# Another order of the operations within a round, on all four engines, during the GRU

**Profiler page.** The page is one execution under the profiler, slowest core; times in us unless marked ns, Lnnn a source line. Parts: engine busy times, 40 slices in busy tenths (PEclk is TensorE's granted clock), DMA queues, the critical chain, the costliest instruction groups (busy, mean ns, idle before and its releaser), DMA issues. The chain is left out here.

```text
span 292.7 us, 7928 instructions; the slowest of 8 cores (281.3 to 292.7 us)
## 1 busy us (share of the span) xinstructions
PE 267.3 (91%) x2079; PEld 251.1 (86%) x2079; DVE 219.0 (75%) x1061; ACT 211.3 (72%) x763; POOL 95.1 (32%) x209
## 2 busy tenths in 40 slices
PE   3599999999999999999999995899899898985994
PEld 3499998999899999999998994898899798975883
DVE  2589999999899999998999864255555555575595
ACT  2479997998899999999988883465364564441873
POOL 4246344436446553444253121000000000031681
PEclk9999999999999999999999998799999999997999
DMA  5589100310200000000000000000000000000003
GB/s 124 154 203 259 28 3 2 83 26 15 65 2 2 2 3 2 1 3 0 3 1 3 0 3 1 0 2 2 13 9 0 11 11 4 16 6 3 1 0 82
DMA packets 18910, 8.44 MB, mean 29 GB/s; under 512 B 4373, under 2 KB 18856, under 8 KB 18856
## 3 DMA queue, kind: packets, MB, share of 16 engines
q1 hardware_dynamic: 18836, 7.81, 10.9%
q10 hardware_dynamic: 20, 0.00, 0.0%
HBM read 6.37 MB, written 1.05 MB: 25 GB/s over the span
## 5 line engine op out<-in xcount | busy, mean ns | idle before, releaser
L1178 PE MATMUL bank<-xa_s,w_t 128*128 128x128 f32 x384 | 69.1, 287 | 0.6 <-DVE pre_s L898 0.3
L1178 PEld LDWEIGHTS bank<-xa_s,w_t 128*128 128x128 f32 x384 | 57.6, 200 | 2.3 <-DVE pre_s L898 1.0
L512 POOL TENSOR_TENSOR zw_s<-z_s,w_s 128x128 f32<-128x128 f32 x64 | 29.3, 459 | 67.7 <-ACT z_s L617 67.5
L1178 PE MATMUL bank<-w_s,w_t 128*128 128x128 f32 x258 | 43.7, 292 | 0.0
L1178 PEld LDWEIGHTS bank<-w_s,w_t 128*128 128x128 f32 x258 | 33.8, 191 | 1.4 <-DVE w_s L912 0.2
L741 ACT ACTIVATE r<-bank 128x128 f32<-128x128 f32 x40 | 11.1, 278 | 32.3 <-PE bank L1178 32.3
L631 ACT ACTIVATE h_a<-x_res,rs_a 128x128 f32<-128x128 f32 x64 | 30.8, 482 | 3.8 <-DVE rs_a L865 3.8
L892 DVE SCALAR_TENSOR_TENSOR hn_s<-bank,bcol,r_s 128x128 f32<-128x128 f32 x64 | 22.3, 348 | 10.8 <-ACT r_s L608 6.6
L540 POOL TENSOR_TENSOR x_res<-x_res,h_own 128x256 f32<-128x256 f32 x4 | 2.9, 752 | 75.0 <-DMA h_own<-h_rows 75.0
L1178 PE MATMUL bank<-m_s,w_t 128*128 128x128 f32 x126 | 26.9, 295 | 0.1
L473 POOL TENSOR_TENSOR rs_a<-rs_a,mhalf 128x2 f32<-128x2 f32 x32 | 25.8, 805 | 2.5
(11 more groups left out here) (210 smaller groups left out, 756.1 us busy)
## 6 DMA issues: line engine op xcount, KB each, us to landing
x_res<-in_x_dram SPq DMA_DIRECT2D x15, 256.0 KB, 5.7
adj_s<-in_adj_dram SPq DMA_DIRECT2D x4, 128.0 KB, 4.6
adjn_scr<-low_s SPq DMA_DIRECT2D x1, 512.0 KB, 4.0
out_dram<-o_s SPq DMA_DIRECT2D x4, 128.0 KB, 2.6
h_own<-h_rows SPq DMA_DIRECT2D x24, 16.0 KB, 1.8
x_res<-in_x_dram SPq DMA_DIRECT2D x2, 128.0 KB, 2.6
w<-in_L_gnn_W_dram SPq DMA_DIRECT2D x2, 128.0 KB, 2.2
w_nat<-in_L_gnn_W_ih_dram SPq DMA_DIRECT2D x1, 192.0 KB, 3.2
```

The source lines that it names most:

```text
L512: g_.tensor_tensor(zw_s[:, :], z_s[:, :], w_s[:, t % 2, :], ALU.mult).then_inc(zo_done, 1)
L1178: return mm(out_, l, r, start=start, stop=True, skip_group_check=True)
```

**Starting point.**

| | before |
|---|---|
| median of 3 runs | 295.4 us (294.38 to 295.94) |
| profiled execution, its own time | 294.64 us |
| span of its slowest core, core 6 (all cores 281.3 to 292.7) | 292.7 us |
| PE, DVE, ACT, POOL busy, share of the span | 91%, 75%, 72%, 32% |
| granted TensorE clock of core 6 | 0.983 |

**Reference program.**

```python
def gru_cell(h, xin):
    gi = xin @ W_ih.T + b_ih
    gh = h @ W_hh.T + b_hh
    i_r, i_z, i_n = jnp.split(gi, 3, axis=-1)
    h_r, h_z, h_n = jnp.split(gh, 3, axis=-1)
    r = jax.nn.sigmoid(i_r + h_r)
    z = jax.nn.sigmoid(i_z + h_z)
    n = jnp.tanh(i_n + r * h_n)
    return (1.0 - z) * n + z * h

def step(W, inp):                       # x: 128x128, A: 128x128, W: 128x128
    x, A = inp                          # x is relu(layernorm(input))
    score = x @ pool_p / p_norm
    vals, idx = jax.lax.top_k(score, k)
    x_hat = x[idx] * jnp.tanh(vals)[:, None]
    W_new = gru_cell(W[-1], x_hat)[None]
    out = A @ (x @ W_new[-1])
    return (W_new, out)
_, outs = jax.lax.scan(step, W0, (x_seq, A_seq))
...
x = x + _L0_gnn_ref(h, adj, ...)        # the layer with the GRU
x = x + _L1_gnn_ref(h, adj, ...)        # a gated sweep over the nodes
x = x + _L2_gnn_ref(h, adj, ...)        # adj @ x and an MLP
x = x + _L3_gnn_ref(h, adj, ...)        # norm, adj, two weights, residual
```

**Modification.** The four lists are put in another order. The step functions, their lags, what they wait for and the number of their instructions stay as they are.

```diff
--- before.py
+++ after.py
@@ -530,9 +530,8 @@
                     g_.affine_select(out=low_s[:, g, :], in_=low_s[:, g, :], compare_op=ALU.is_ge, fill=0.0, base=0,
                                      pattern=[[-1, P]], channel_multiplier=1).then_inc(s_lowm, 1)
 
-            pipeline(T, [(GRU, gate_z), (GRU + 5, own(rstd_b)),
-                         (1, second(rstd_a)), (3, pool_norm), (0, clear_links),
-                         (0, mask_links), (0, mask_low), (0, fold_constants)])
+            pipeline(T, [(0, fold_constants), (GRU, gate_z), (0, mask_links), (1, second(rstd_a)), (GRU + 5, own(rstd_b)),
+                             (0, mask_low), (0, clear_links), (3, pool_norm)])
 
 
             pool.wait_ge(s_hown, 16 * (NBK - 1) * G)
@@ -725,9 +724,10 @@
                                  scale=beta_cols[:, 0:1], bias=beta_cols[:, 1:2]).then_inc(s_rows, 1)
 
             more = []
-            pipeline(ROUNDS, [(GRU, chain(sig_r)), (6, chain(tanh_score)), (GRU, chain(sig_z)), (GRU, chain(tanh_n)), (7, chain(copy_xa)), (4, chain(relu_a)),
-                             (1, chain_copies), (GRU + 1, own(copy_wn)), (GRU + 7, own(relu_b)), (0, first_lane), (GRU + LATE, but_last(copy_ht)), (GRU + 8, last(copy_ht)), (0, all_more),
-                             (6, copy_weights1), (0, copy_weights2), (0, prep_copies), (0, fold_weights)])
+            pipeline(ROUNDS, [(GRU, chain(sig_r)), (6, chain(tanh_score)), (GRU, chain(sig_z)), (GRU, chain(tanh_n)),
+                             (0, first_lane), (6, copy_weights1), (1, chain_copies), (4, chain(relu_a)), (0, prep_copies),
+                             (0, copy_weights2), (GRU + LATE, but_last(copy_ht)), (0, fold_weights), (GRU + 1, own(copy_wn)),
+                             (GRU + 8, last(copy_ht)), (0, all_more), (7, chain(copy_xa)), (GRU + 7, own(relu_b))])
 
 
             def next_gate_input(m, k, lane):
@@ -1006,12 +1006,11 @@
                     v.tensor_tensor(beta_cols[:, :], brel_col[:, :], bPrep[:, 2 * P:2 * P + 2], ALU.add).then_inc(s_fold, 1)
 
             more = []
-            pipeline(ROUNDS, [(GRU, chain(gate_n)), (2, chain(second(mean_rstd_a))), (GRU + 6, own(mean_rstd_b)), (GRU, chain(gate_n2)), (6, chain(rank)), (0, chain(stats_a)),
-                             (GRU, chain(new_m)), (1, chain(aggregate_a)), (GRU, chain(new_w)),
-                             (6, chain(picks)), (5, chain(score_a)),
-                             (GRU + 2, own(x1)), (GRU + 3, own(stats_b)), (GRU + 4, own(aggregate_b)),
-                             (2, pool_square), (7, biases), (0, biases1), (0, r_biases), (0, row_sums), (0, adj_eps), (0, scale_low), (0, link_flags),
-                             (0, more_sweeps), (0, fold_weights), (0, all_more)])
+            pipeline(ROUNDS, [(5, chain(score_a)), (GRU, chain(gate_n)), (1, chain(aggregate_a)), (GRU, chain(gate_n2)), (7, biases),
+                             (0, chain(stats_a)), (0, fold_weights), (6, chain(rank)), (GRU, chain(new_m)), (0, r_biases),
+                             (0, more_sweeps), (2, chain(second(mean_rstd_a))), (GRU, chain(new_w)), (0, adj_eps), (0, scale_low),
+                             (0, link_flags), (0, row_sums), (GRU + 4, own(aggregate_b)), (GRU + 2, own(x1)), (2, pool_square),
+                             (6, chain(picks)), (0, biases1), (0, all_more), (GRU + 3, own(stats_b)), (GRU + 6, own(mean_rstd_b))])
 
 
             def xp_sum(m, k, lane):
@@ -1365,11 +1364,11 @@
                     ins.then_inc(s_rows_ps, 1)
 
             more = []
-            pipeline(ROUNDS, [(GRU, chain(gru_state)), (GRU, chain(gru_state_w)), (GRU - 1, chain(gru_in_r)), (6, chain(spread)),
-                             (7, chain(pick_rows)), (1, prep_chains), (GRU - 1, chain(gru_in_z)), (GRU - 1, chain(gru_in_n)),
-                             (GRU + 1, own(turn_w)), (GRU + 2, own(layer0)), (GRU + LATE, but_last(turn_h)), (GRU + 8, last(turn_h)),
-                             (0, prep_turns), (0, count_chains), (0, fold_weights), (GRU - 1, chain(gru_kept)),
-                             (6, turn_weights1), (0, turn_weights2), (0, first_lane)])
+            pipeline(ROUNDS, [(GRU, chain(gru_state)), (0, turn_weights2), (GRU, chain(gru_state_w)), (1, prep_chains),
+                             (6, turn_weights1), (GRU + 1, own(turn_w)), (GRU + 2, own(layer0)), (0, count_chains), (0, prep_turns),
+                             (0, first_lane), (0, fold_weights), (6, chain(spread)), (GRU + 8, last(turn_h)), (7, chain(pick_rows)),
+                             (GRU - 1, chain(gru_in_r)), (GRU + LATE, but_last(turn_h)), (GRU - 1, chain(gru_in_n)),
+                             (GRU - 1, chain(gru_in_z)), (GRU - 1, chain(gru_kept))])
 
 
             def next_gate_input(m, k, lane):
```

**Outcome.** Run time went down by 1.3%.

The changed kernel takes 290.96 us (median of 4 runs, 289.83 to 292.42) against 295.04 us for the kernel before (4 runs, 294.38 to 295.94): the ratio is 0.9868, with a 95% interval of 0.9828 to 0.9907. That is 4.1 us less.

A forecast was written before the change was run, and what follows sets the result against it. The prediction took the GRU loop to be bounded by its own latency, with ScalarE's work close behind. It took 0.07 us from each of about 62 steps, 4.4 us, giving 291.0 us, range 286.0 to 295.5 us.

The forecast's parts named there:

- What bounds the GRU: GRU steps: one loop over ScalarE, VectorE and TensorE, bounded by its own latency; a good step takes 2.36 us.
- ScalarE's work is the next limit: GRU steps: ScalarE, busy 28.79 of 30 us, keeps its work, so at most 0.1 us a step can be had there.
- Nothing behind the GRU: Stages behind the GRU: no gain taken from them.
- The gap before pre_s: VectorE, hn_s to pre_s: 0.56 us falls to 0.38 us on every second step, 0.09 us on the mean.
- TensorE gives back little: TensorE's 0.28 us wait for the r gate gets filled, but input products waiting for pre_s still precede m_s's product.
- The rival way: Late xa_s copy, early picks or n product first push m_s's product by 0.07 us a step: about 299.5 us; slower 0.15.

**Why the prediction held, and which of its steps did not.**

**The time.** The prediction was 291.0 us, in a range of 286.0 to 295.5 us; the kernel took 290.96 us. That is closer than the reasoning earned: the term that carries the sum was too large, one that was put at next to nothing is as large as what is left of it, and the start was missing. (Its sum, 0.07 us for each of 62 steps, gives 4.3 us and not 4.4.)

**What bounds the GRU.** The prediction said that each step is a loop over ScalarE, VectorE and TensorE with a latency of some 2.36 us, with ScalarE's work close behind. The loop and its latency held: no step of either kernel is shorter than 2.35 us. The main cause of the gain is that VectorE and TensorE now reach the loop's operations with less side work ahead of them: the 63 steps took 159.96 us before and 156.46 us after (mean of the cores), 0.056 us a step, where 0.07 us was predicted. On core 6, where it is 0.061 us, 0.025 us are the distance from hn_s to pre_s on VectorE (0.414 to 0.389 us), and another 0.025 us the distance from m_s to its product on TensorE (0.403 to 0.378 us). 63 x 2.36 = 148.7 us would be the floor, so the change took 3.5 of 11.3 us. A good part of the gain is in few steps: three of the 63 gave 1.55 us of it (mean of the cores). That ScalarE's work is the next limit did not hold: although it was busy for 28.79 of 30 us, r started 0.53 us after TensorE's product of m_s in 54 of 61 steps, before and after.

**Nothing behind the GRU.** This held: 110.6 us before and 110.7 us after.

**The gap before pre_s was mis-sized.** The prediction took 0.09 us a step from VectorE's small operation rs_a, which stood between the two operations that make the input of tanh. It read one step in which they were 0.56 us apart, and took it for every second step; on core 6 they were more than 0.45 us apart in 13 of the 64. Over the steps the distance fell from 0.414 to 0.389 us, 0.025 us a step. With rs_a moved alone the gap closed just as much (0.386 us), the 63 steps shortened by 0.7 us and the kernel took 292.96 us (ratio 0.9928). So the mechanism is there and is worth less than a third of the term. Part of the closed gap turned into another wait: with VectorE's new list alone, the product of m_s came 0.416 us after m_s in place of 0.403 us.

**"TensorE gives back little" was wrong.** The prediction put nothing for it in its sum, since the input products of the n and z gates still lie ahead of the product of m_s. In the step it read, which at 2.36 us was already as short as any, there was nothing to gain (the product came 1.83 us after r). On the mean over the steps of core 6 it came 1.99 us after r before and 1.93 us in the changed kernel. What counts is the other work that stood between the gates' products and that of m_s in the steps that have some. With TensorE's new list the product came 0.378 to 0.381 us after m_s in each of the three profiled kernels that have it, and 0.403 to 0.416 us in the five that don't. A step of before, core 6, in which the core's own graph is worked on, and the same step after:

```profile
111.36 0.21 PEld L1317 LDWEIGHTS bank<-power,flag_t 128*128 128x128 bf16 x2
111.53 0.53 PEld L1178 LDWEIGHTS bank<-xa_s,w_t 128*128 128x128 f32 x4
111.71 0.28 DVE L905 TENSOR_TENSOR m_s<-omz_s,n_s 128x128 f32<-128x128 f32 x1
...
112.20 0.30 PEld L1178 LDWEIGHTS bank<-m_s,w_t 128*128 128x128 f32 x2
...
112.73 0.28 ACT L608 ACTIVATE r_s<-bank 128x128 f32<-128x128 f32 x1
```
```profile
108.17 0.21 PEld L1316 LDWEIGHTS bank<-power,flag_t 128*128 128x128 bf16 x2
...
108.95 0.75 PEld L1177 LDWEIGHTS bank<-xa_s,w_t 128*128 128x128 f32 x6
...
109.43 0.29 DVE L905 TENSOR_TENSOR m_s<-omz_s,n_s 128x128 f32<-128x128 f32 x1
...
109.84 0.30 PEld L1177 LDWEIGHTS bank<-m_s,w_t 128*128 128x128 f32 x2
...
110.37 0.28 ACT L607 ACTIVATE r_s<-bank 128x128 f32<-128x128 f32 x1
```

Before, the product of power stands right ahead of the last gate products, and that of m_s starts 0.49 us after m_s; in the changed kernel it is done at the head of the round, and the distance is 0.41 us. In both r starts 0.53 us later. The largest case is step 57, in which products that prepare a later layer stood in that place: 1.10 us from m_s to its product before, 0.64 us after; with TensorE's list alone in the kernel of before this step took 3.04 us in place of 3.33 us.

**ScalarE's order was not priced at all, and it is what binds the lists together.** ScalarE's new list put alone into the kernel of before makes it slower, 298.46 against 294.93 us (ratio 1.0135), for its copies out of the shared PSUM bank then come ahead of TensorE's writes to it. TensorE's list alone gained nothing either (296.04 us, ratio 1.0036): it shortened the way from m_s to its product, and lost as much where TensorE waited for ScalarE's copies of the turned weights. With all lists changed but ScalarE's, TensorE has the same wait, and the kernel took 292.70 us. By the profiles ScalarE's list is worth 1.1 us of the steps there; the timed runs, which reach from 291.54 to 293.84 us without it and from 289.83 to 292.42 us with it, overlap. The gains of the lists don't add up; the spare work that two engines hand to each other must move on both.

**What GpSimd's list is worth on its own was not tried,** so its share of the 1.1 us that it brings with TensorE's is open. Step 25 points at it, the one with the largest gain. There VectorE's flags of the links, which stood ahead of hn_s, waited for GpSimd's mask in the kernel before, and the mask stood behind rs_a in GpSimd's list:

```profile
77.54 0.29 POOL L521 TENSOR_SCALAR_AFFINE_SELECT links<-links 128x128 f32<-128x128 f32 x1
...
77.87 0.29 DVE L978 TENSOR_SCALAR link_flag<-links 128x128 bf16<-128x128 f32 x1 [0.68 <-POOL links L521]
```

This step took 3.21 us before (mean of the cores), 2.94 us with VectorE's list alone, where the flags still waited 0.4 us, and 2.43 us with TensorE's and GpSimd's lists added, where they didn't wait. That is 0.5 of the 1.1 us; that it is the mask which moved ahead of rs_a, and not TensorE's list, was not tried apart.

**The start of the GRU was missing.** The prediction looked only at steps in full swing. VectorE's new list brings the score to its head, and so the first r gate comes at 14.41 us in place of 16.24 us (14.80 us with the score alone moved, 293.62 us in all). The other lists take that back: 15.68 us with those of TensorE and GpSimd added, 16.35 us with ScalarE's too. TensorE's new order has the spread and the picks of later graphs ahead of the gate inputs of the first one. The spread waits for VectorE there, and the first gate inputs start behind it, at 14.21 us; with VectorE's list alone they start ahead of it, at 11.44 us. TensorE's part of the timeline before the first r gate, core 0, of the changed kernel and then with VectorE's list alone:

```profile
13.12 0.45 PE L1212 MATMUL bank<-ident,score 128*128 128x128 f32 x1 [0.42 <-DVE junk L878]
13.41 0.80 PE L1220 MATMUL bank<-pick,h_a 128*128 128x128 f32 x2
...
14.21 1.49 PE L1177 MATMUL bank<-xa_s,w_t 128*128 128x128 f32 x6
15.49 1.49 PE L1177 MATMUL bank<-w_s,w_t 128*128 128x128 f32 x6
```
```profile
11.44 0.79 PE L1177 MATMUL bank<-xa_s,w_t 128*128 128x128 f32 x2 [0.15 <-ACT xa_s L647]
12.03 0.42 PE L1212 MATMUL bank<-ident,score 128*128 128x128 f32 x1
12.24 0.64 PE L1220 MATMUL bank<-pick,h_a 128*128 128x128 f32 x2
12.67 1.06 PE L1177 MATMUL bank<-xa_s,w_t 128*128 128x128 f32 x4
13.52 1.33 PE L1177 MATMUL bank<-w_s,w_t 128*128 128x128 f32 x6
```

That is why VectorE's list alone, which shortens the steps by only 1.3 us, took 290.86 us, as little as all four lists together: start and steps add up to 173.1 us there and to 172.8 us in the changed kernel.

**The rival way.** The prediction feared that the n product ahead of the z product would wait for pre_s and push the product of m_s. It does wait: TensorE's weight loads waited 4.0 us for pre_s (17 times) in the changed kernel from 30 to 150 us, 0.8 us (2 times) before. But it waits in time that was free: the product of m_s starts 0.06 us sooner after r than before.

The Trainium skill, in "Perfetto Trace Analysis", Identifying the Most-Contended Engine, says to take occupancy as the sign of the bottleneck and to work on the engine with the highest first. Here ScalarE was busy for 28.79 of 30 us before and 28.34 us after with the same work; the time came from the order in which VectorE and TensorE reach the loop's operations, and no work was taken from ScalarE.

**What to carry to other kernels.**

Where several engines share a loop by fixed lists, move the spare work that one engine hands to another on both sides or on neither: one list alone cost 3.5 us here, and the same list was worth 1.1 us of the steps beside the others. Size a gap by its mean over all steps, not by the step in which it is seen best, and ask what waits next once it is closed. Measure the loop link by link down to the operation that releases the next one: here it shows that r followed TensorE's product by the same 0.53 us in nearly every step, which a busy share of 96% of ScalarE hides. Look at the filling of the pipeline on its own: an order that is good in full swing can start it later, and here VectorE's list with the old orders of the others brought as much as the whole change.

**What was not expected of the hardware.**

- A short operation whose inputs are ready costs nothing between two dependent ones on VectorE. hn_s to pre_s takes 0.38 to 0.39 us with nothing between, and 0.39 us with the aggregate of 0.17 us there, while independent neighbours follow each other after 0.27 us though each is 0.35 us long. The Trainium skill, in "VectorE: DVE Perf Modes", The DRAIN you can't avoid, speaks of a flush of the pipeline after every operation and says that a next operation that isn't held starts earlier; these starts agree with the latter.
- Six passes of f32 products took 1.49 us before the first r gate and 0.83 us in the steps, while the granted clock stands at 1.00 for the whole stretch. On core 6 the fast pace, by which one such product takes 0.27 us in place of 0.42 us, came from about 12 us on with VectorE's list alone, and was not there at 17 us in the changed kernel. No run here shows what sets it.
